# Computing the scatter positions of the relation-ordered records one stage earlier, and spreading their scatter over other stages

## The diff under test

The positions in relation order are computed in `dense_attention`, behind the weighting on VectorE. The 40 buckets are taken in four batches of ten, since less memory is free there; the marks are made twice, once for the totals and once for the positions. The two matmuls with the totals stand ahead of the third group of tiles, in two PSUM banks that are free because groups now have three tiles (`TOGETHER`), not four. GpSimd scatters two of the 17 units in `spline_network`, behind the tile-order ones, eleven in `dense_mean` and four in the first `relational`; in the second it only loads the sorted records.

```diff
--- before.py
+++ after.py
@@ -873,7 +873,8 @@
 
 
 
-    TOGETHER = 4
+    TOGETHER = 3
+    BATCH = NBA // 4
     HALF = AW // 2
     ks = ExitStack()
     with ks:
@@ -891,6 +892,15 @@
         h_in, ones_set, diagonal_set, spread, row_set, turned = (
             sem(n) for n in ("h_in", "ones_set", "diagonal_set", "spread", "row_set", "turned"))
         plain_set, marked_set, topped, exponents_set = (sem(n) for n in ("plain_set", "marked_set", "topped", "exponents_set"))
+        iota_b, tri = sb("iota_b", [P, NBA]), sb("tri", [P, P])
+        row_end, row_tot, off = sb("row_end", [EP, NBA]), sb("row_tot", [EP, NBA]), sb("off", [EP, NBA])
+        nchunk, nchunk_i, end_chunk = sb("nchunk", [P, NBA]), sb("nchunk_i", [P, NBA], I32), m.end_chunk
+        pos, part, tmp_i = sb("pos", [EP, EC]), sb("part", [EP, EC]), sb("tmp_i", [EP, 2, EC], I32)
+        cum = m.hT[:, :, :, :].rearrange("p b k n -> p (b k n)")[0:EP, 0:BATCH * EC]
+        ind = m.stage[:, :, :].rearrange("p s d -> p (s d)")[0:EP, 0:BATCH * EC // 2].bitcast(F16)
+        cube = lambda a: a.rearrange("p (b c) -> p b c", b=BATCH)
+        by_batch = lambda a: a.rearrange("p (q b) -> p q b", b=BATCH)
+        made, totals, ends_set, placed = (sem(n) for n in ("made", "totals", "ends_set", "placed"))
         low_set, small_set = sem("low_set"), sem("small_set")
         powered, weighed, summed, rest_sum = (sem(n) for n in ("powered", "weighed", "summed", "rest_sum"))
         left, dve = sem("left"), sem("dve")
@@ -923,6 +933,11 @@
             @block.gpsimd
             def _(pool):
                 pool.memset(h_and_one[:, :, D:AW], 1.0).then_inc(ones_set, 1)
+                pool.iota(iota_b[:, :], [[1, NBA]], base=0, channel_multiplier=0,
+                          allow_small_or_imprecise_dtypes=True).then_inc(made, 1)
+                pool.affine_select(out=tri[:, :], in_=m.ones[:, :], compare_op=ALU.is_gt, fill=0.0,
+                                   base=0, pattern=[[1, P]], channel_multiplier=-1).then_inc(made, 1)
+                pool.wait_ge(placed, 1)
 
             @block.vector
             def _(v):
@@ -950,6 +965,51 @@
                     v.scalar_tensor_tensor(out=counts[:, d, :], in0=steep[b], scalar=1.0, in1=counts[:, d, :],
                                            op0=ALU.min, op1=ALU.mult).then_inc(weighed, 1)
 
+                link = ch.link
+
+                def mark(q):
+                    link(v.tensor_tensor(cube(ind), m.keyA[:, :].unsqueeze(1).broadcast_to([EP, BATCH, EC]),
+                                         iota_b[0:EP, q * BATCH:(q + 1) * BATCH].unsqueeze(2).broadcast_to([EP, BATCH, EC]),
+                                         op=ALU.is_equal))
+
+                v.wait_ge(made, 2)
+                for q in range(NBA // BATCH):
+                    mark(q)
+                    link(v.tensor_reduce(row_tot[:, q * BATCH:(q + 1) * BATCH], cube(ind), AX.X, ALU.add))
+                v.sem_inc(totals, 1)
+                v.wait_ge(ends_set, 1)
+                link(v.tensor_scalar(nchunk[:, :], m.ps[:, 7, 0:NBA], 127.0, None, ALU.add))
+                link(v.tensor_copy(nchunk_i[:, :], nchunk[:, :]))
+                link(v.tensor_scalar(nchunk_i[:, :], nchunk_i[:, :], 7, None, ALU.arith_shift_right))
+                link(v.tensor_copy(nchunk[:, :], nchunk_i[:, :]))
+                link(v.tensor_scalar(m.emptyA[:, :], nchunk[:, :], 0.0, -MARK, ALU.is_equal, ALU.mult))
+                link(v.tensor_tensor_scan(end_chunk[:, :], nchunk[:, :],
+                                          m.zeros[:, 0:1].broadcast_to([P, NBA]), 0.0, ALU.add, ALU.add))
+                link(v.tensor_tensor(nchunk[:, :], end_chunk[:, :], nchunk[:, :], op=ALU.subtract))
+                link(v.tensor_scalar(off[:, :], nchunk[0:EP, :], float(P), -1.0, ALU.mult, ALU.add))
+                link(v.tensor_tensor(off[:, :], off[:, :], m.ps[0:EP, 6, 0:NBA], op=ALU.add))
+                for q in range(NBA // BATCH):
+                    last = v.tensor_tensor_scan(row_end[:, q * BATCH:(q + 1) * BATCH], row_tot[:, q * BATCH:(q + 1) * BATCH],
+                                                m.zeros[0:EP, 0:1].broadcast_to([EP, BATCH]), 0.0, ALU.add, ALU.add)
+                link(last)
+                link(v.tensor_tensor(by_batch(off[:, :])[:, :, 1:BATCH], by_batch(off[:, :])[:, :, 1:BATCH],
+                                     by_batch(row_end[:, :])[:, :, 0:BATCH - 1], op=ALU.subtract))
+                for q in range(NBA // BATCH):
+                    mark(q)
+                    link(v.tensor_tensor_scan(cum, ind, m.zeros[0:EP, 0:1].broadcast_to([EP, BATCH * EC]), 0.0, ALU.add, ALU.add))
+                    link(v.tensor_tensor(cube(cum), cube(cum), off[:, q * BATCH:(q + 1) * BATCH].unsqueeze(2)
+                                         .broadcast_to([EP, BATCH, EC]), op=ALU.add))
+                    link(v.tensor_tensor(cum, cum, ind, op=ALU.mult))
+                    into = part if q else pos
+                    link(v.tensor_reduce(into[:, :], cube(cum).rearrange("p b c -> p c b"), AX.X, ALU.add))
+                    if q:
+                        link(v.tensor_tensor(pos[:, :], pos[:, :], part[:, :], op=ALU.add))
+                link(v.tensor_copy(tmp_i[:, 0, :], pos[:, :]))
+                link(v.tensor_scalar(tmp_i[:, 1, :], tmp_i[:, 0, :], 127, None, ALU.bitwise_and))
+                link(v.tensor_scalar(tmp_i[:, 0, :], tmp_i[:, 0, :], 7, None, ALU.arith_shift_right))
+                v.scalar_tensor_tensor(out=m.posA[:, :], in0=tmp_i[:, 1, :], scalar=float(NCA),
+                                       in1=tmp_i[:, 0, :], op0=ALU.mult, op1=ALU.add).then_inc(placed, 1)
+
             @block.scalar
             def _(a):
                 a.wait_ge(low_set, 1)
@@ -993,6 +1053,11 @@
                 pe.wait_ge(ones_set, 1)
                 pe.wait_ge(exponents_set, 1)
                 for tiles in groups:
+                    if tiles is groups[2]:
+                        pe.wait_ge(made, 2)
+                        pe.wait_ge(totals, 1)
+                        pe.matmul(m.ps[0:EP, 6, 0:NBA], tri[0:EP, 0:EP], row_tot[:, :], start=True, stop=True)
+                        pe.matmul(m.ps[:, 7, 0:NBA], m.ones[0:EP, :], row_tot[:, :], start=True, stop=True).then_inc(ends_set, 1)
                     for d in range(T):
                         pe.wait_ge(weighed, d + 1)
                         for t in tiles:
@@ -1020,15 +1085,10 @@
         rstd, nbias, rdeg = sb("rstd", [P, T]), sb("nbias", [P, T]), sb("rdeg", [P, T])
         bias = m.stage[:, 2, :]
         weights = m.rows[:, :, :]
-        iota_b, iota_c, tri = sb("iota_b", [P, NBA]), sb("iota_c", [1, NCA]), sb("tri", [P, P])
-        row_end, row_tot, off = sb("row_end", [EP, NBA]), sb("row_tot", [EP, NBA]), sb("off", [EP, NBA])
-        nchunk, nchunk_i, end_chunk = sb("nchunk", [P, NBA]), sb("nchunk_i", [P, NBA], I32), sb("end_chunk", [P, NBA])
-        cnt, pos, tmp_i = sb("cnt", [1, NCA]), sb("pos", [EP, EC]), sb("tmp_i", [EP, 2, EC], I32)
-        cum = m.region[0:EP, 0:NBA * EC]
-        ind = m.region[0:EP, NBA * EC:NBA * EC * 3 // 2].bitcast(F16)
+        iota_c, cnt = sb("iota_c", [1, NCA]), sb("cnt", [1, NCA])
+        end_chunk = m.end_chunk
         mapw = m.region[0:1, 0:NCA * NBA].rearrange("p (c b) -> p c b", b=NBA)
-        cube = lambda a: a.rearrange("p (b c) -> p b c", b=NBA)
-        made, totals, ends_set, placed, mapped = (sem(n) for n in ("made", "totals", "ends_set", "placed", "mapped"))
+        made, mapped = (sem(n) for n in ("made", "mapped"))
         root_asked, root_done, norm_set, deg_set = (sem(n) for n in ("root_asked", "root_done", "norm_set", "deg_set"))
         h_ready, summed, neigh_ready, turned, copied = (sem(n) for n in ("h_ready", "summed", "neigh_ready", "turned", "copied"))
         whole, added, loaded, next_in, dve = (sem(n) for n in ("whole", "added", "loaded", "next_in", "dve"))
@@ -1052,13 +1112,8 @@
 
             @block.gpsimd
             def _(pool):
-                pool.iota(iota_b[:, :], [[1, NBA]], base=0, channel_multiplier=0,
-                          allow_small_or_imprecise_dtypes=True).then_inc(made, 1)
                 pool.iota(iota_c[:, :], [[1, NCA]], base=0, channel_multiplier=0,
                           allow_small_or_imprecise_dtypes=True).then_inc(made, 1)
-                pool.affine_select(out=tri[:, :], in_=m.ones[:, :], compare_op=ALU.is_gt, fill=0.0,
-                                   base=0, pattern=[[1, P]], channel_multiplier=-1).then_inc(made, 1)
-                pool.wait_ge(placed, 1)
                 beside(pool)
 
             @block.scalar
@@ -1105,10 +1160,6 @@
                     last.then_inc(whole, 1)
 
                 sums(0)
-                pe.wait_ge(totals, 1)
-                pe.wait_ge(made, 3)
-                pe.matmul(m.ps[0:EP, 6, 0:NBA], tri[0:EP, 0:EP], row_tot[:, :], start=True, stop=True)
```

(49 more changed lines are left out.)

## The computation

```python
h = relu(layernorm(x)); x = x + attention_then_splines(h)   # L0: softmax over edges, then B-spline network
h = relu(layernorm(x)); x = x + mean_conv(h)                # L1: relu([h, mean of neighbours] @ W + b)
h = relu(layernorm(x)); x = x + relational(relational(h))   # L2: 8 edge types, 4 basis matrices, two rounds
h = relu(layernorm(x)); x = x + fused_gat(h)                # L3: 4 edge types, 8 heads, weighted over the types
```

## Baseline

| | busy us | share of the span |
|---|---|---|
| TensorE matmul | 2235.1 | 80% |
| VectorE | 2032.1 | 72% |
| ScalarE | 1478.9 | 53% |
| GpSimd | 1439.8 | 51% |

### Its profile

How to read it: one execution, slowest core, us unless ns; L and a number is a source line. 1 busy time by engine, 2 the same in 40 slices (tenths; PEclk the granted TensorE clock), 3 DMA queues, 4 the chain that set the end, 5 groups by cost and what they waited for, 6 DMA issues and landing times. The chain is left out here.

```text
span 2808.9 us, 33100 instructions
## 1 busy us (share of the span) xinstructions
PE 2235.1 (80%) x7361; PEld 1112.2 (40%) x7362; DVE 2032.1 (72%) x4001; ACT 1478.9 (53%) x3808; POOL 1439.8 (51%) x1266
## 2 busy tenths in 40 slices
PE   1987647899996997849888963996599945699988
PEld 1744436644442443323333421332334314344445
DVE  6898875276666617966776992556599969799976
ACT  0137864488881004536653533663366635688854
POOL 0000000277771568987776996774377720577700
PEclk9979988999998999979999986998699975799999
DMA  2000040300003112338773335775111231577710
GB/s 103 23 1 1 1 152 10 106 3 3 3 3 138 32 33 66 127 134 276 209 260 94 134 138 187 211 211 139 14 46 44 47 121 53 159 208 204 199 42 26
DMA packets 128566, 278.03 MB, mean 99 GB/s; under 512 B 33761, under 2 KB 36598, under 8 KB 128442
## 3 DMA queue, kind: packets, MB, share of 16 engines
q0 software_dynamic: 62480, 150.74, 20.4%
q1 hardware_dynamic: 65962, 125.83, 12.5%
HBM read 208.77 MB, written 67.34 MB: 98 GB/s over the span
## 5 line engine op out<-in xcount | busy, mean ns | idle before, releaser
L1647 PE MATMUL ps<-rows,stage 128*128 128x512 f32 x704 | 350.4, 619 | 135.0 <-DMA rows<-rel_table,ix_src 122.0
L157 POOL DMA_INDIRECT recA<-rec_blk,pos_blk x170 | 417.9, 2459 | 72.6 <-issue 41.5
L1580 POOL DMA_INDIRECT rows<-rel_table,ix_src x352 | 344.1, 978 | 120.8 <-PE ps L1647 55.0
L1629 DVE TENSOR_TENSOR region<-region,ps 128x512 f32 x352 | 241.9, 687 | 135.1 <-PE ps L1647 105.4
L1483 POOL DMA_INDIRECT rows<-xt_table,ib x208 | 201.3, 968 | 206.9 <-ACT ib L1451 143.0
L2107 PE MATMUL ps<-region,own 128*128 128x512 f32 x640 | 284.4, 604 | 0.0
L1972 PE MATMUL ps<-region,rows 128*128 128x512 f32 x640 | 276.3, 593 | 0.0
L157 POOL DMA_INDIRECT recC<-rec_blk,pos_blk x170 | 226.2, 1331 | 72.6 <-issue 42.5
L1647 PEld LDWEIGHTS ps<-rows,stage 128*128 128x128 f32 x704 | 119.1, 192 | 363.1 <-issue 239.9
L1356 DVE TENSOR_REDUCE rows<-ps 128x8 f32<-128x1024 f32 x208 | 241.9, 1219 | 23.5 <-PE ps L1409 20.2
L1460 ACT ACTIVATE stage<-rows,region 128x64 f32<-128x64 f32 x832 | 220.4, 336 | 45.0 <-DMA rows<-xt_table,ib 32.4
(11 more groups left out here) (368 smaller groups left out, 4212.1 us busy)
## 6 DMA issues: line engine op xcount, KB each, us to landing
rel_table<-region SPq DMA_DIRECT2D x20, 1024.0 KB, 4.4
rel_table<-rows SPq DMA_DIRECT2D x20, 1024.0 KB, 4.0
xt_table<-stage SPq DMA_DIRECT2D x40, 256.0 KB, 2.1
region<-xt_table SPq DMA_DIRECT2D x10, 1024.0 KB, 13.7
region<-in_w SPq DMA_DIRECT2D x9, 1024.0 KB, 20.3
region<-in_spline_wT SPq DMA_DIRECT2D x8, 1024.0 KB, 7.7
region<-in_basis SPq DMA_DIRECT2D x8, 1024.0 KB, 8.7
count_table<-region SPq DMA_DIRECT2D x10, 640.0 KB, 2.9
```

The lines of the kernel that those rows point to most:

```text
L157: pool.indirect_dma_start(out=self.table, out_offset=bass.IndirectOffsetOnAxis(ap=m.pos_blk[:, u, j:j + 1], axis=0), in_=m.rec_blk[:, u, j ...
L1580: pool.indirect_dma_start(out=m.rows[:, c % G, :], out_offset=None, in_=table, in_offset=bass.IndirectOffsetOnAxis(ap=index[:, c:c + 1], a ...
L1629: v.tensor_tensor(acc, acc, m.ps[:, 2 * s, :], op=ALU.add).then_inc(added, 1)
L1647: pe.matmul(m.ps[:, 2 * s, :], onehot[:, c % HOT, :], m.rows[:, g, :], start=True, stop=True).then_inc(summed, 1)
```

## Timing with the edit

The edit cost 0.85% of the run time.

The kernel after took 2834.0 us (median of eight, 2830.1 to 2838.3) against 2812.8 us (eight runs, 2799.6 to 2819.9): ratio 1.0085, 95% interval 1.0065 to 1.0106. The change made the kernel slower, by about 1%. The profiled execution took 2833.7 us.

The account below looks back on a forecast made before the run. Five stages, each closed by a wait of all engines, were summed separately, with GpSimd and VectorE becoming last: 22 + 33 + 4 - 9 - 35 = +15, plus 2 us for the clock, gave 2830 us, range 2804 to 2854.

Parts of the forecast that it names:

- forecast +22: End of the attention stage: VectorE's positions start after the late totals and end near 85 us, not 64, adding 22 us.
- forecast were 54: Attention stage, VectorE behind the totals: repeated compare, scan and reduce, an addition, a product and small ones, 54 us.
- forecast +33: Spline network: GpSimd has no room, so two more units, four blocks of 8.4 us, add 33 us.
- forecast +4: Mean stage: GpSimd becomes last with 22 blocks, 198 against 195 us with landing, adding 4 us.
- TensorE's wait for the totals: Mean stage: this wait of 11.7 us was to go.
- forecast -9 and -35: Relational stages: first closed by stores instead of scatters, -9 us; second loses VectorE's 40.3 us idle except the last store, -35.
- forecast +2 for the clock: Whole kernel: 2 us added for a TensorE clock that falls in the longer gaps.
- The strongest other way: Spline network: GpSimd slack takes 20 scatters beside the products, +33 nears 0, about 2797 us; no separate chance given.

## Review

### Why the prediction was right

Forecast were 2830 us, 17 us above the kernel before; measured were 2834 us, 21 above, slower by 0.85%. The main cause: the change empties the tails of scatters of the two relational stages (-8.0 and -33.7 us in the traces), but it puts the work into three stages that had too little room for it, and there GpSimd or VectorE becomes the last engine (+34.7, +21.5 and +3.5 us). A tail is the time in which scatters still run when VectorE has ended its mixing; a unit of scatters is two blocks of five.

**Attention stage, forecast +22, measured +21.5.** VectorE idled 64.3 us at its end. The positions took it 72.0 us, 15.6 for the totals and 56.4 behind them (forecast were 54), and between the two it waited 14.1 us, because TensorE sums the totals over the partitions only behind its second group of tiles: 72.0 + 14.1 - 64.3 is 21.8. With the two matmuls put midway through the second group, and nothing else changed, the wait was 3.6 us and the next stage began 9.9 us earlier, though TensorE's products ended no earlier. TensorE and ScalarE, done at 534.9 us, had 21 us to spare.

**Spline network, forecast +33, measured +34.7.** Before the change GpSimd was busy there to within 7.1 us of the stage's end, and the landing of its last scatters and the load of the sorted records (4.0 us) filled that gap. Twenty more scatters had to stand alone, 8.4 us for each block of five. With these two units run in the second relational stage instead, the network took 335.1 us instead of 368.0, and the kernel 2799.5 us instead of 2834.0.

**Mean stage, forecast +4, measured +3.5.** TensorE's wait for the totals went, as said: with nine units instead of eleven the stage took 182.0 us, 13 less than before the change. With eleven GpSimd ends 14 us behind VectorE, the stage takes 198.3 us, and that gain is lost.

**Relational stages, forecast -9 and -35, measured -8.0 and -33.7.** These sizes were right for the trace from which they were read, but they are not properties of the kernel before. A second profile of it had these stages 9.6 and 12.2 us shorter with the same instructions, because the number of scatters that get through beside VectorE's mixing differs (in the second relational stage 18 of 60 left behind it in one, 8 in the other; in the first 6 and none). What the change wins there is therefore 42 us against the one trace and 20 against the other, and its total cost was 0.85% in one comparison and 1.5% in another. The forecast took the tail of one trace for a fixed term; that was its weak step. The kernel after takes 2834 us either way. That it came out within 1% of the kernel before is luck in this sense: beside the runs of the kernel before at 2791 us the same change is slower by over 1%.

**The rest, forecast +2 for the clock, measured +5.1.** About 3 us of it are the projection of the last layer, which took 19.0 us instead of 16.1 from its first to its last copy with the clock granted at 0.50 (its level of 1.2 GHz) in the 10 us where the first trace of the kernel before had 0.68. TensorE had stood without products for 17.7 us ahead of it in both, and the second trace of the kernel before took 18.8 us too. So this is spread between executions and not shown to come from the change: no run shows the clock term of the forecast.

The strongest other way, slack for the scatters beside the spline network, was worth 33 us: with the two units taken out of it the kernel took 2799.5 us. The slack was not there, as the 7.1 us had said.

The Trainium skill, page "SBUF — State Buffer", section "SBUF: two separate sides", says that a VectorE instruction with two inputs in SBUF and a GpSimd instruction that reads SBUF exclude each other on a shared pair of ports for a whole instruction. The traces agree in part. In the eight traces 89 of the scatters of records lasted 7 to 27 us, and none of the others more than 1.9. Each of the 89 began under VectorE instructions with two inputs and ended 1.05 to 1.08 us behind the end of VectorE's work at its first pause of 0.06 us or more. Most stood beside the mixing, an unbroken stream of such instructions. One in each trace of a kernel with the moved positions stood in the mean stage, beside one long instruction. After the change it is (VectorE, then GpSimd):

```profile
983.46 8.81 DVE L1183 TENSOR_TENSOR region<-end_chunk,mean_iota_c 1x8320 f32<-1x8320 f32 x1
999.84 8.80 DVE L1187 TENSOR_REDUCE mean_cnt<-region 1x208 f32<-1x8320 f32 x1
```

```profile
983.92 9.41 POOL L157 DMA_INDIRECT recA<-rec_blk,pos_blk  x1 [0.31 <-issue]
...
1003.02 1.20 POOL L157 DMA_INDIRECT recA<-rec_blk,pos_blk  x1 [0.91 <-POOL rec_blk L153]
```

Beside the instruction with two inputs the scatter took 9.41 us; beside the one with a single input, as long and 16 us later, the scatters took 1.2 us. Under the mixing it is not one instruction that holds a scatter: they are 0.67 us apart, and a held scatter stays held over ten and more of them until the pause, while most scatters get through in 1.2 to 1.7 us. What decides which one is held was not tested and stays open.

### What to carry to other kernels

Work moved off the engine that closes one stage must be priced in the stage that receives it, by what that engine has left there until the last engine's end: 7 us of room, already taken by a load, for 34 us of scatters cost 33 us, and a mixing that outlasted them by 124 us took the same scatters for nothing. Idle time is room only for a chain that can begin in it; a result that crosses to a busy engine and back (here 14 us for two small matmuls in program order) shortens it. A tail read from one trace should be looked up in a second before it is called a gain, when the engines in it contend.

The idea of the change is not refuted by its time; its distribution of the work is. Three edits were each run alone and took off 33 us (no scatters in the spline network), 16 us (nine units in the mean stage) and 10 us (the totals earlier), by the stages. All three together would give 2834 - 33 - 16 - 10 = 2775 us, an estimate that nobody ran, against 2790 us for the kernel before. It would put 40 scatters into the second relational stage, where 42 were done before the mixing ended even in the slower of the two traces.

### What the runs showed that was not expected

GpSimd's indirect scatters beside VectorE's unbroken stream of two-input fp32 instructions fall into different rhythms from one execution to the next: mostly 3 or 4 per 16.1 us in one and 5 in another. A held scatter ends about 1.06 us behind the next pause of VectorE, and a pause of less than 0.1 us was enough for that; at the change to the last tile, which had no pause, it stayed held for the 16 us of that tile as well. With the 11 units of the kernel before in the relational stages its time ranged from 2785 to 2820 us; with 4 units there, all done 45 and 64 us before the mixing ended in the two traces, the kernel after stayed between 2830 and 2841 us over twelve runs. What starts the one rhythm or the other is not known.
